# The square root's table and the queries' weights at the head of ScalarE's work in an eight-core cross-attention kernel

## The chip, the cores and the metric

The kernel runs on the eight cores of one Trainium2 chip, the same program on each, with no exchange between them. The time is that of the slowest core, in microseconds (us). The profile is of one execution, and where a text names no core it means core 3, the slowest in that execution.

## The reference, cut to what matters

Each core computes 512 rows of a gated block: attention over 2048 context rows, then a feed-forward part that picks one of 64 units in each of 32 groups.

```python
x = x + tanh(g_xattn) * attention(layernorm(x), ctx, ctx, mask, Wq, bq, Wk, bk, Wv, bv)
x = x + tanh(g_ffn)   * ffn(layernorm(x), m1, m2, mb, w1, w2, b2)
# layernorm: (x - mean) / sqrt(var + eps); attention: 16 heads of 32 columns, softmax over 2048 keys
# ffn: logits = (x @ m1) @ m2 + mb; one unit of 64 kept per group; relu; second product; + b2
```

The change lies in the first projections: the keys of the first 512 context rows, the layer norm of the core's rows, and their queries.

## The kernel before, in words

Every float32 operand of a projection is split into a float16 high part and a float16 low part, and a product is three matmuls (high by high, high by low, low by high). ScalarE writes the high parts, VectorE or GpSimd the low ones. Context comes in four chunks of 512 rows, c0 to c3. Weights and chunks are loaded in halves of 512 KB by SyncE's queue in a fixed order: the keys' weights k and the chunk c0 half by half, then the core's rows x, then two small biases. The queries' weights q go into the place of k, so SyncE sends them only when VectorE has made k's low parts; the values' weights v follow when c0's low parts are made, and the mask and the two gates behind them.

The work of each engine is an order written out by hand. TensorE does the first keys (K0, four groups in four banks of PSUM), then four turned tiles of the normalised rows ("T", 16 transposes against an identity, in the four other banks), then the queries (48 matmuls, L628, in the banks that K0 used), then the first values, and from there a long list of steps (keys, values) between which lie the products that find the softmax's maxima (L677).

ScalarE splits k and c0, half by half (L426). Then it walks the list of steps: it leaves each bank by copying it to float16 with a bias (K: L447, T: L453, Q: L451), and has other work hung between: behind K0's first group the square root of the layer norm (`norm_root`, L138), behind K0's fourth group the split of q, behind the last T the split of v, and later the high parts of the feed-forward weights (L462), which come in by GpSimd's queue and go out to DRAM again ("spill").

VectorE makes the low parts of k and c0, then the statistics of the rows, waits for the root, scales it (L124 to L132), normalises the rows (L545), and then takes the low parts of K0 (L510) and T (L507). GpSimd makes an identity at its start (`ident_ready`), waits until the rows are normalised (`ln_step` at 10), and makes the low parts of q and v (L376). The first transpose on TensorE waits for the same mark.

ScalarE's functions need their table in place: a load of a table stands in the trace where the function asked for is not in the one that is in.

Of the kernel before, what the change touches and what calls it, by code (L numbers as in the profile page):

```python
# [15 lines left out]
F32 = mybir.dt.float32  # L16
F16 = mybir.dt.float16
I32 = mybir.dt.int32
ACT = mybir.ActivationFunctionType
# [3 lines left out]
P = 128  # L23
# [14 lines left out]
GROUPS = H // HG  # L38
# [96 lines left out]
def norm_root(act, n, small, sqrt_done, step):  # L135

    act.wait_ge(step, LN_STEPS * n + 4)
    act.activation(small[:, 1, :], small[:, 0, :], ACT.Sqrt).then_inc(sqrt_done, 1)  # L138
# [12 lines left out]
def project(nc, ctx, arena, ident, banks, x, ctxT, mask, WqT, WkT, WvT, bq, bk, stacks, V, maxima, neg_max, shift, shift_loaded, w1, w2,  # L151
# [6 lines left out]
    K, Q = stacks  # L158
# [16 lines left out]
    def number(kind, c, at):  # L175
        return STEPS.index((kind, c, at))
# [19 lines left out]
    def sb(name, shape, dt):  # L196
        return ctx.enter_context(nc.sbuf_tensor(name, shape, dt))

    def sem(name):
        return ctx.enter_context(nc.semaphore("p_" + name))  # L200
# [18 lines left out]
    stats = sb("stats", [P, ST, 6], F32)  # L219
    moments = sb("moments", [P, 3, ST], F32)  # L220
    small = sb("small", [P, 5, ST], F32)

    loaded = [[sem(f"loaded{i}{h}") for h in range(2)] for i in range(STAGES)]
    consts_loaded = sem("consts_loaded")
# [2 lines left out]
    ident_ready = sem("ident_ready")  # L227
# [7 lines left out]
    ln_step = sem("ln_step")  # L235
    sqrt_done = sem("sqrt_done")
# [21 lines left out]
    def wait_loaded(eng, name, half):  # L258
        n = load_of[name]
        eng.wait_ge(loaded[n % STAGES][half], 16 * (n // STAGES + 1))  # L260
# [5 lines left out]
    def spill_place(n):  # L266
        return part(source(("c1", "c2")[n % SPILL_RING // 2]), n % 2)

    def spill_out(n):

        pair, half = (w_pair["q"], spill_pair)[n % OUT_RING // 2], n % 2
        return pair[:, :, half * HALF:(half + 1) * HALF, :]

    def part(tensor, half):
        return tensor[:, half * HALF:(half + 1) * HALF, :]

    def source(name):
        return stage[load_of[name] % STAGES]

    def split_to(name, pairs, w):  # L280
        return pairs[:, PAIR[name]] if name[0] == "c" else w[name]

    def hi_buffer(kind, c):
        return 2 if kind == "Q" else c % 2
# [6 lines left out]
    def bank_of(n):  # L291

        return banks[:, RING + n % RING if STEPS[n][0] == "T" else n % RING, :]

    def sets_of(c):
        return [i for i, item in enumerate(SETS) if item[0] == c]
# [118 lines left out]
    def scalar(act):  # L415
        def split(name, halves=range(2)):

            if name == "c1":
                act.wait_ge(bank_filled, number("Q", 0, GROUPS - 1) + 1)
            elif name == "c2":  # L420
                act.wait_ge(bank_filled, number("V", 0, ST - 1) + 1)
            elif name == "c3":
                act.wait_ge(bank_filled, number("V", 1, ST - 1) + 1)
            for half in halves:
                wait_loaded(act, name, half)
                act.activation(part(split_to(name, pair_h, w_h), half), part(source(name), half), ACT.Copy  # L426
                               ).then_inc(split_hi, 1)

        def leave(n):

            kind, c, at = STEPS[n]
            bank = bank_of(n)
            if kind == "K" and c >= 2 and at == 0:
                act.wait_ge(high_stored[f"K{c - 2}"], HIGHS)
            if kind == "K" and c >= 2:
                act.wait_ge(set_filled, 2 * (sets_of(c - 2)[-1] + 1))
            act.wait_ge(bank_filled, n + 1)
            if kind == "V":
                if c == 2:
                    act.wait_ge(spread_ready, 1)  # L440
                if c == 3:
                    act.wait_ge(low_stored["K2"], LOWS)
                    act.wait_ge(low_stored["K3"], LOWS)
                act.activation(V[:, c * ST + at, :], bank, ACT.Copy).then_inc(values_out, 1)
                return
            if kind == "K":
                ins = act.activation(out_h[:, hi_buffer(kind, c), at, :], bank, ACT.Identity, bias=bk_f[:, at:at + 1])  # L447
            elif kind == "Q":
                if at == 0:
                    act.wait_ge(bias_ready, 1)  # L450
                ins = act.activation(out_h[:, hi_buffer(kind, c), at, :], bank, ACT.Identity, bias=bq_s[:, at:at + 1])  # L451
            else:
                ins = act.activation(pair_h[:, PAIR["x"], at, :], bank, ACT.Copy)  # L453
            ins.then_inc(hi_done, 1)

        def spill_hi_of(n):

            act.wait_ge(spill_loaded[n % SPILL_RING], 16 * (n // SPILL_RING + 1))

            if n >= OUT_RING:  # L460
                act.wait_ge(spill_stored[n % OUT_RING], 16 * (n // OUT_RING))
            act.activation(spill_out(n)[:, 0], spill_place(n), ACT.Copy).then_inc(spill_hi, 1)  # L462

        for half in range(2):
            split("k", [half])
            split("c0", [half])
        act.wait_ge(consts_loaded, 16 * 2)
        for n, (kind, c, at) in enumerate(STEPS):
            leave(n)
            if (kind, c, at) == ("K", 0, 0):  # L470
                norm_root(act, 0, small, sqrt_done, ln_step)
            if (kind, c, at) == ("K", 0, GROUPS - 1):
                split("q")
            if (kind, at) == ("T", KT - 1):
                split("v")
            if (kind, at) == ("Q", GROUPS - 1):
                split("c1")
            if (kind, c, at) == ("V", 0, ST - 1):
                split("c2")
            if (kind, c, at) == ("V", 1, ST - 1):  # L480
                split("c3")
            if (kind, c, at) == ("K", 2, 0):
                act.wait_ge(gates_loaded, 16 * 2)
                act.activation(gate[:, 1, :], gate[:, 0, :], ACT.Tanh)
            if n in SPILL_STEPS:
                spill_hi_of(SPILL_STEPS.index(n))
# [85 lines left out]
    def tensor(pe):  # L572
# [118 lines left out]
        for n in range(FIRST_SET, len(STEPS)):  # L691
            step(n)

    return Stage(sync, gpsimd, scalar, vector, tensor, {
        "bank_filled": bank_filled, "steps": len(STEPS), "values_out": values_out, "set_free": set_free,
        "rows_stored": rows_stored, "rows": 16 * ROW_DMAS, "high_stored": high_stored, "highs": HIGHS,
# [809 lines left out]
def build(nc, x, ctxT, mask, g_attn, g_ffn, WqT, bq, WkT, bk, WvT, bv, m1, m2, mb, w1, w2, b2, out):  # L1506
    with ExitStack() as ctx:
        def sb(name, shape, dt):
# [14 lines left out]
        gate = sb("gate", [P, 2, 2], F32)  # L1523
        arena = sb("arena", [P, ARENA // 2], F16)
        projected = project(nc, ctx, arena, ident, banks, x, ctxT, mask, WqT, WkT, WvT, bq, bk, (K, Q), V, maxima, neg_max, shift,
                            shift_loaded, w1, w2, w_spilled, spill_stored, g_attn, g_ffn, gate)
        x_f = carve(arena, AT_SPILL, (ST, D), F32)
# [93 lines left out]
```

## Time and profile before

| what | value |
|---|---|
| median of 3 runs | 431.11 us (431.06 to 431.54) |
| the profiled execution's own time | 430.39 us |
| its span on the slowest core (core 3) | 428.2 us |
| spans of the eight cores | 424.6 to 428.2 us |
| TensorE busy | 401.5 us, 94% |
| VectorE, GpSimd, ScalarE busy | 79%, 57%, 50% |
| TensorE's share of the chain that ended last | 78% |

The execution's own time is 2.2 us longer than the span of its slowest core: what lies outside the first and the last instruction. A busy TensorE is not one at its peak, since the ends of matmuls are modelled; what counts below is where it waits and for whom.

### The profile page before, as it was taken

The page shows a single profiled execution, that of the slowest core. Times are in us where ns is not written, and L with a number is a line of the kernel's source. Part 1 is how long each engine was busy: PE and PEld are TensorE (multiplying, and loading weights), DVE is VectorE, ACT ScalarE, POOL GpSimd, SP SyncE. Part 2 cuts the span into 40 slices and gives each one's busy share as a digit, 9 for nine tenths or more (in the row PEclk, how much of TensorE's full clock was granted, in tenths as well). Part 3 has the DMA queues.
Part 4 walks back from the last instruction along what each step waited for, and adds up shares of the span by engine and source line. Part 5 has one row for each costly group of instructions (what it writes and reads, how often), then busy time and mean ns, then how long its engine had stood idle before and what let it go on. Part 6 is the DMA issues. An engine that isn't in the chain of part 4 may idle for free.

```text
span 428.2 us, 5970 instructions; the slowest of 8 cores (424.6 to 428.2 us)
## 1 busy us (share of the span) xinstructions
PE 401.5 (94%) x2124; PEld 145.2 (34%) x2124; DVE 337.0 (79%) x663; ACT 212.4 (50%) x369; POOL 244.9 (57%) x124
## 2 busy tenths in 40 slices
PE   1989999999999999999999999999979499999996
PEld 0444334334432222222222222222264254444443
DVE  2667898899889898888889888668567879797841
ACT  4464433843348677676766766898920111111100
POOL 1074385899856989989989898988820010101000
PEclk9999999999999999999999999999998699999999
DMA  7979999969985700600006000451001122223230
GB/s 215 286 203 242 255 145 308 332 224 322 350 277 155 237 4 1 182 16 2 0 7 192 0 2 0 100 147 52 23 4 24 26 49 49 51 50 75 49 75 24
DMA packets 41261, 50.90 MB, mean 119 GB/s; under 512 B 20096, under 2 KB 29968, under 8 KB 40976
## 3 DMA queue, kind: packets, MB, share of 16 engines
q1 hardware_dynamic: 36624, 33.75, 30.8%
q0 software_dynamic: 4608, 16.78, 12.4%
q8 instruction: 17, 0.28, 0.3%
q14 instruction: 12, 0.10, 0.1%
HBM read 29.11 MB, written 9.44 MB: 90 GB/s over the span
## 4 chain that ended last, share of the span: by engine, by line
PE 78%; DVE 10%; DMA 6%; ACT 3%; issue 2%; POOL 1%; SPq 0%; DVEq 0%; ACTq 0%
PE banks L1052 14%; PE banks L1039 13%; PE banks L145 11%; PE banks L147 10%; PE banks L146 10%; PE banks L1015 8%; DMA arena<-in_w 4%; PE banks L1058 4%; DVE maxima L938 2%; PE banks L677 2%; PE banks L646 2%; PE banks L628 2%; DVE banks L519 2%; DMA arena<-in_ctxT 2%; POOL arena L394 1%
## 5 line engine op out<-in xcount | busy, mean ns | idle before, releaser
L905 ACT ACTIVATE arena<-banks 128x512 f32<-128x512 f32 x256 | 134.8, 599 | 43.8 <-PE banks L1039 42.4
L938 DVE TENSOR_REDUCE maxima<-banks 128x1 f32<-128x512 f32 x144 | 93.3, 686 | 17.4 <-PE banks L1015 16.7
L1039 PE MATMUL banks<-Q_stack,K_stack 98*128 98x512 f16 x256 | 84.1, 382 | 0.6 <-DMA Q_stack<-shift 0.4
L519 DVE CUSTOM_DVE_ANT_0 banks<-banks,arena 128x512 f32<-128x512 f32 x112 | 73.9, 722 | 5.8 <-PE banks L677 5.8
L1052 PE MATMUL banks<-arena,V 128*32 128x512 f32 x512 | 69.0, 604 | 0.6 <-ACT arena L891 0.6
L1208 POOL TENSOR_TENSOR V<-V,arena 128x512 f32<-128x512 f32 x4 | 5.1, 1266 | 100.3 <-PE banks L147 100.3
L856 POOL TENSOR_TENSOR arena<-arena 128x1536 f32<-128x1536 f32 (+1 forms) x16 | 50.9, 3179 | 17.9 <-ACT arena L905 17.9
L1015 PE MATMUL banks<-K_stack,Q_stack 97*128 97x512 f16 x144 | 55.2, 383 | 1.9 <-DVE maxima L938 1.0
L956 DVE TENSOR_TENSOR banks<-banks,arena 128x512 f32<-128x512 f32 (+1 forms) x59 | 48.2, 818 | 9.9 <-ACT arena L905 9.6
L1039 PEld LDWEIGHTS banks<-Q_stack,K_stack 98*128 98x128 f16 x256 | 22.6, 97 | 88.0 <-ACT arena L905 70.2
L861 POOL TENSOR_TENSOR arena<-arena 128x1536 f32<-128x1536 f32 (+1 forms) x16 | 50.9, 3180 | 2.3
L866 POOL TENSOR_TENSOR arena<-arena 128x1536 f32<-128x1536 f32 (+1 forms) x15 | 48.5, 3233 | 2.1
L1228 ACT ACTIVATE arena<-arena 128x512 f16<-128x512 f32 x15 | 9.4, 630 | 74.2 <-DVE arena L1343 74.2
L145 PE MATMUL banks<-arena 128*128 128x512 f16 x120 | 45.8, 381 | 0.0
L146 PE MATMUL banks<-arena 128*128 128x512 f16 x120 | 45.5, 379 | 0.0
L147 PE MATMUL banks<-arena 128*128 128x512 f16 x120 | 45.5, 379 | 0.0
L376 POOL TENSOR_TENSOR arena<-arena 128x1024 f16<-128x1024 f32 x10 | 21.1, 2149 | 34.5 <-ACT arena L426 34.5
L394 POOL TENSOR_TENSOR arena<-arena 128x1024 f16<-128x1024 f32 x16 | 35.0, 2186 | 9.7 <-ACT arena L462 9.5
L145 PE MATMUL banks<-K_stack,arena 128*128 128x512 f16 (+1 forms) x80 | 27.0, 347 | 1.5 <-DVE K_stack L1291 1.5
L146 PE MATMUL banks<-K_stack,arena 128*128 128x512 f16 (+1 forms) x80 | 27.1, 347 | 0.0
L147 PE MATMUL banks<-K_stack,arena 128*128 128x512 f16 (+1 forms) x80 | 27.1, 347 | 0.0
L145 PE MATMUL banks<-K_stack 128*128 128x512 f16 x64 | 25.3, 396 | 0.0
(139 smaller groups left out, 519.3 us busy)
## 6 DMA issues: line engine op xcount, KB each, us to landing
arena<-in_w POOLq DMA_DIRECT2D x16, 512.0 KB, 11.4
w_spilled<-arena POOLq DMA_DIRECT2D x16, 512.0 KB, 9.1
K_stack<-w_spilled SPq DMA_DIRECT2D x6, 1024.0 KB, 9.7
arena<-in_ctxT SPq DMA_DIRECT2D x8, 512.0 KB, 7.6
K_stack<-arena SPq DMA_DIRECT2D x32, 128.0 KB, 7.5
K_stack<-V SPq DMA_DIRECT2D x16, 128.0 KB, 7.0
arena<-w_spilled SPq DMA_DIRECT2D x2, 1024.0 KB, 13.4
arena<-in_WkT SPq DMA_DIRECT2D x2, 512.0 KB, 5.7
```

Of the source, the lines that this page charges most:

```text
L145: pe.matmul(out, lh, rh, start=start and k == tiles[0], stop=False)
L146: pe.matmul(out, lh, rl, start=False, stop=False)
L147: last = pe.matmul(out, ll, rh, start=False, stop=stop and k == tiles[-1])
L519: dve.tensor_tensor_reduce(out=bank, in0=bank, in1=mask_b[:, c * N:(c + 1) * N], scale=1.0, scalar=LOWEST, op0=ALU.add, op1=ALU.max, accum ...
L856: pool.tensor_tensor(total[:, 0:own], probs[0, 0][:, 0:own], probs[0, 1][:, 0:own], ALU.add).then_inc(pool_summed, 1)
L861: pool.tensor_tensor(total[:, 0:own], total[:, 0:own], probs[1, 0][:, 0:own], ALU.add).then_inc(pool_summed, 1)
L866: pool.tensor_tensor(total[:, 0:own], total[:, 0:own], probs[1, 1][:, 0:own], ALU.add).then_inc(pool_summed, 1)
L905: act.activation(probs[u % 2, jj][:, h, :], banks[:, score_bank(SCORES * u + q), :], ACT.Exp).then_inc(exp_done, 1)
L938: dve.tensor_reduce(maxima[:, g, column:column + 1], bank, AX_X, ALU.max).then_inc(slot_free, 1)
L1015: pe.matmul(bank, Q[0:ONE_ROW, g, h, s * P:(s + 1) * P], K[0:ONE_ROW, h, c, g, :], start=True, stop=True).then_inc(slot_filled, 1)
L1039: pe.matmul(banks[:, score_bank(n), :], K[0:ROWS, h, j // ST, g, j % ST * P:(j % ST + 1) * P], Q[0:ROWS, g, h, :], start=True, stop=True). ...
L1052: last = pe.matmul(banks[h * W:(h + 1) * W, O_BANK, :], V[:, 2 * p + jj, g * P + h * W:g * P + (h + 1) * W], probs[u % 2, jj][:, h, :], st ...
```

## The change

ScalarE's list alone is edited. One root of one column of the identity is taken at the head of it, so that the root's table is the first that is loaded. The real root and the split of the queries' weights are taken out from between the banks of the first keys, and stand ahead of all of them, behind the splits of k and c0. A tile of one column is added for the result of the first root, which nothing reads.

```diff
@@ project
     small = sb("small", [P, 5, ST], F32)
+    warm = sb("p_warm", [P, 1], F32)
@@ project.scalar
+        act.wait_ge(ident_ready, 1)
+        act.activation(warm[:], ident[:, 0:1], ACT.Sqrt)
         for half in range(2):
             split("k", [half])
             split("c0", [half])
+        norm_root(act, 0, small, sqrt_done, ln_step)
+        split("q")
         act.wait_ge(consts_loaded, 16 * 2)
         for n, (kind, c, at) in enumerate(STEPS):
             leave(n)
-            if (kind, c, at) == ("K", 0, 0):
-                norm_root(act, 0, small, sqrt_done, ln_step)
-            if (kind, c, at) == ("K", 0, GROUPS - 1):
-                split("q")
             if (kind, at) == ("T", KT - 1):
                 split("v")
```

## Rows read from the trace of the kernel before

**Rows 1.** The page, busy time by engine: TensorE's part of the line.

```profile
PE 401.5 (94%) x2124; PEld 145.2 (34%) x2124; DVE 337.0 (79%) x663; ACT 212.4 (50%) x369; POOL 244.9 (57%) x124
```

**Rows 2.** Cores: span and mean granted clock, of two of the eight.

```profile
core 3: 428.2 us, clock 0.988
...
core 5: 426.9 us, clock 0.992
```

**Rows 3.** Waits, first 130 us: who waited for whom, total, times, longest (us).

```profile
PE banks L596 <- DVE arena L545: 1.5, 1, 1.5
...
PE banks L677 <- DVE maxima L519: 0.8, 3, 0.4
```

**Rows 4.** Timeline of ScalarE, core 3: start, length, instruction, idle time before it.

```profile
0.74 1.28 ACT L426 ACT_TABLE_LOAD   x1 [0.74 <-PEq L1614]
4.27 1.06 ACT L426 ACTIVATE arena<-arena 128x1024 f16<-128x1024 f32 x1 [2.24 <-DMA arena<-in_WkT]
...
18.19 0.69 ACT L447 ACTIVATE arena<-banks,bk_f 128x512 f16<-128x512 f32 x1 [5.18 <-PE banks L147]
18.89 1.28 ACT L138 ACT_TABLE_LOAD   x1
20.19 0.20 ACT L138 ACTIVATE small<-small 128x4 f32<-128x4 f32 x1
20.30 1.25 ACT L447 ACTIVATE arena<-banks,bk_f 128x512 f16<-128x512 f32 x2
22.01 0.69 ACT L447 ACTIVATE arena<-banks,bk_f 128x512 f16<-128x512 f32 x1 [0.46 <-PE banks L147]
22.59 1.99 ACT L426 ACTIVATE arena<-arena 128x1024 f16<-128x1024 f32 x2
24.49 2.05 ACT L453 ACTIVATE arena<-banks 128x512 f16<-128x512 f32 x4
```

**Rows 5.** Timeline of VectorE, core 3, around the root.

```profile
17.38 0.16 DVE L116 SCALAR_TENSOR_TENSOR small<-small 128x4 f32<-128x4 f32 x1
20.43 0.18 DVE L124 RECIPROCAL small<-small 128x4 f32<-128x4 f32 x1 [2.88 <-ACT small L138]
```

**Rows 6.** Timeline of TensorE, core 3: the transposes.

```profile
23.50 1.94 PE L596 MATMUL banks<-ident,arena 128*128 128x128 f32 x16 [1.53 <-DVE arena L545]
```

**Rows 7.** Chain that ended last, the queries' part: start, length, what.

```profile
26.59 7.31 PE banks L628 x33
```

**Rows 8.** Load of the queries' weights, second half, core 3: issue and landing.

```profile
L313 SPq DMA_DIRECT2D arena<-in_WqT x1: 469/469/469, 12.5 to 12.5; - x1
...
DMA to landing us min/median/max: 6.2/6.2/6.2
```

**Rows 9.** Timeline of GpSimd, core 3: low parts of q and v.

```profile
23.80 8.39 POOL L376 TENSOR_TENSOR arena<-arena 128x1024 f16<-128x1024 f32 x4 [21.71 <-ACT arena L426]
```

**Rows 10.** Timeline of ScalarE, core 2: K0's last group.

```profile
22.44 0.69 ACT L447 ACTIVATE arena<-banks,bk_f 128x512 f16<-128x512 f32 x1 [0.46 <-PE banks L147]
```

**Rows 11.** Load of the queries' weights, second half, core 2.

```profile
L313 SPq DMA_DIRECT2D arena<-in_WqT x1: 471/471/471, 12.5 to 12.5; - x1
...
DMA to landing us min/median/max: 8.0/8.0/8.0
```

**Rows 12.** Timeline of ScalarE, core 5: K0's last group.

```profile
23.15 0.69 ACT L447 ACTIVATE arena<-banks,bk_f 128x512 f16<-128x512 f32 x1 [0.46 <-PE banks L147]
```

**Rows 13.** Load of the queries' weights, second half, core 5.

```profile
L313 SPq DMA_DIRECT2D arena<-in_WqT x1: 469/469/469, 12.8 to 12.8; - x1
...
DMA to landing us min/median/max: 9.1/9.1/9.1
```

**Rows 14.** Stretch 24 to 26 us, core 3: busy time by engine, clock, DMA share, GB/s.

```profile
24.00:26.00 2.00, 2.00 (x16) 1.38 (x13) 2.00 (x5) 2.00 (x5) 2.00 (x2) 1.00 0.22 78
```

**Rows 15.** Timeline of ScalarE, core 3, near 82 us.

```profile
81.58 1.06 ACT L462 ACTIVATE arena<-arena 128x1024 f16<-128x1024 f32 x1 [0.65 <-DMA arena<-in_w]
82.55 0.67 ACT L447 ACTIVATE arena<-banks,bk_f 128x512 f16<-128x512 f32 x1
```

## Prediction, made before the change was run

> **What bounds the kernel now.** I read the busy times first: TensorE is busy for 401.5 us, 94% [rows 1], so time can only be won where it waits. The waits of the first 130 us name two places where it does once its work has begun: 1.5 us in front of the transposes, for the normalised rows, and 0.8 us in three pieces in front of the maxima's products, for VectorE [rows 3]. The timelines around the first of these then show the cause, step by step.
>
> On core 3 VectorE has the variance ready at 17.38 + 0.16 = 17.54 [rows 5]. ScalarE is idle by then, waiting for the bank of the first keys (5.18 us idle), because that bank stands ahead of the root in its list. It leaves the bank (18.19 to 18.88), loads the root's table (18.89, 1.28 us) and takes the root (20.19 to 20.39) [rows 4]. VectorE goes on at 20.43 [rows 5], and the transposes start at 23.50, 3.07 us after that; TensorE had finished the keys at 23.50 - 1.53 = 21.97 [rows 6].
>
> A second delay lies behind it and is no idle time in front of the transposes. ScalarE leaves K0's last bank at 22.01, splits q (22.59, 1.99 us for two halves), and only then leaves the four turned tiles: 24.49 + 2.05 = 26.54 [rows 4]. The chain that ended last shows TensorE going through 33 matmuls of the queries without a break from 26.59 [rows 7]: the last turned tile's high part is what starts that stretch. So the figure to forecast is when that last tile leaves ScalarE. From K0's last bank to it are 26.54 - 22.01 = 4.53 us.
>
> **The change part by part.** *The warm root.* One activation of 0.20 us (the real root's row, with four columns instead of one) and the table load of 1.28 us, which is there today too, at 0.74. Both end before the first half of k arrives: ScalarE is idle 2.24 us there [rows 4]. If the load were put behind the wait for the identity, the 2.04 us that remain would still cover most or all of its 1.28. Nothing is added. Identity and Copy run after the root's table is in without a further load (20.30, 22.59, 24.49 in rows 4), so one load goes away: 1.28 us off ScalarE's stretch between K0's first and second bank.
>
> *The root ahead of the first bank.* ScalarE now waits for the variance, not the bank. Queued behind that wait are the split of q and K0's first bank, due at 18.19. The root runs 17.6 to 17.8, VectorE goes on at 17.84, 2.59 us earlier, and the rows are ready at 23.50 - 2.59 = 20.91. That is before TensorE ends the keys (21.97), so the 1.53 us vanish and the transposes follow the keys at once.
>
> *The split of q ahead of the banks.* It costs 1.99 us as before, but now in front of K0's banks, and it must wait for its weights. Their second half is sent at 12.5 and lands 6.2 later, at 18.7 [rows 8]. So the split ends at about 18.75 + 1.06 = 19.8, and K0's banks follow one each 0.56 to 0.58 us (two take 1.25 against 0.69 for one): the fourth could leave from 19.8 - 0.1 + 3 x 0.57 = 21.4, so it leaves when it is full, at 22.01, as now. The turned tiles follow at 22.59 and end 2.05 later, at 24.64 instead of 26.54: **1.90 us earlier** on core 3. The later K0 banks harm nobody: VectorE takes their low parts only after the rows, and TensorE needs their banks only for the queries.
>
> On other cores the weights land later. The new end of the last tile is the later of (K0's last bank + 0.58 + 2.05) and (end of the split + 2.2 + 2.05). Core 2: landing 12.5 + 8.0 = 20.5, split ends 21.6, last tile 25.85, against 22.44 + 4.53 = 26.97 now: 1.12 earlier [rows 10, 11]. Core 5: landing 12.8 + 9.1 = 21.9, split ends 23.0, last tile 27.25, against 23.15 + 4.53 = 27.68: 0.43 earlier [rows 12, 13].
>
> ScalarE's list taken in strict order is what makes this: a row shows it, for at 81.58 it waits 0.65 us for a transfer and the bank's leaving behind it follows only at 82.55 [rows 15]. The Trainium skill says so of ScalarE's queue too ("TensorE: Matmul & The Clock Gate", the table at its head: strict first in, first out, where TensorE may reorder weight loads), and it speaks against moving work that waits for a transfer in front of work that does not; without it all cores would gain the 1.90 and the sum would be 429.2, and the row of this kernel agrees with it.
>
> *GpSimd.* Its low parts of q, 8.39 / 4 = 2.1 us a half [rows 9], start when the rows are ready: on core 3 20.91 instead of 23.80, done at about 25.1. TensorE wants them after the 16 first products, of which 13 lie behind the last tile: 24.7 + 13 x 0.22 = 27.6 (7.31 / 33 = 0.22 each). Covered by 2.5 us; on core 5 done by 23.0 + 4.2 = 27.2 against 27.25 + 2.9 = 30.1.
>
> *Transfers.* Nothing moves on SyncE's queue. The load of c1 waits for the last transpose and the store of K0 for its low parts, so both start about 1.5 us earlier on core 3. The transfer engines have room for that: their share is 0.22 in 24 to 26 us [rows 14].
>
> **The sum.** TensorE's later work follows from the queries on without a wait but the 0.8 us, so what the queries gain goes to the end. In the profiled execution core 3 would end at 428.2 - 1.9 = 426.3 and core 5 at 426.9 - 0.43 = 426.5 [rows 2]; with the 2.2 us outside the span (430.39 - 428.2) it would take 428.7 instead of 430.39, 1.7 less. But which core ends last differs from one execution to the next, and the profiled one is 0.7 below the median of 431.11. I take the mean of the three worked cores, (1.90 + 1.12 + 0.43) / 3 = 1.15, off the median: **430.0 us**. The bounds are 1.90 off (429.2) and 0.43 off (430.7).
>
> **The rivals.** *A core with late weights sets the end.* Then the time falls by 0.43 as on core 5: 430.7, not to be told from no change (0.2%, 0.86 us, is about what a measurement of this kernel can tell). For it: the core with the late start has late weights too. Against: core 3, the last one here, has early ones.
>
> *Slower: the weights land later than the old order needed them.* The place is the split of q on ScalarE, with K0's banks queued behind it. It breaks even where the landing is 4.53 - 4.25 - 1.1 = -0.82, that is 0.82 us before K0's last bank leaves: 22.33 on core 5, which has 21.9. Each us beyond costs one. If the last core's weights came later by as much as core 5's do after core 2's (1.4 us), the last tile would leave at 28.65 instead of 27.68, 1.0 later: 432.1. Against it: none of the cores that I worked out is past the point.
>
> *The gain is given back near 82 us.* There ScalarE waits for a transfer of feed-forward weights ahead of a bank's leaving [rows 15], and TensorE loses the 0.8 us. If these transfers kept their old times, TensorE would come 1.9 us earlier and wait that much longer on core 3: 431.1. Against it: the transfers are set off by ScalarE's own steps, which come earlier, and the share of 0.22 shows where the room is.
>
> **How the numbers follow.** Forecast (0.9 to 2.0 less) 0.62; late weights on the last core 0.24; given back at 82 us 0.08; slower 0.06. So faster 0.62, same 0.24 + 0.08 = 0.32, slower 0.06. The range reaches up to 431.1, which takes in the second and third case, and down to 429.0: 1.90 off, and a part of the 0.8 us that may go with other transfer times.
>
> **What would show it.** Right: one table load in the first 70 us of ScalarE, at its head; the root near 17.8; no wait of TensorE for the rows (L545) in front of the transposes; the turned tiles leaving straight behind K0's banks; the queries' unbroken stretch beginning about 24.7 on a core with early weights, and on one with late weights at landing + 5.3. Wrong: ScalarE waiting long for q's weights, with all four K0 banks full behind it; a wait of TensorE for GpSimd's low parts of q; or a longer wait near 82 us than 0.8.

## Result, and the profile after

Over 20 executions of each kernel the median was 429.93 us with the change and 431.28 us before. The ratio is 0.9972, with a 95% interval of 0.9964 to 0.9981: about 1.2 us faster, against 1.15 forecast. (Executions in which a whole die ran slower count in none of the ratios and in none of the medians further down; without them the two medians here are 429.90 and 431.25.) The same kernel was measured twice more, beside other kernels and on two different chips: 0.9957 (0.9932 to 0.9983) and 0.9985 (0.9967 to 1.0002).

In the profiled execution core 2 was the last, with a span of 428.1 us. The change moves line numbers by one to three: L426 is now L427, L447 L448, L453 L454, L596 L598, L628 L630. ScalarE's timeline on core 2 answers to [rows 4] (start, length, instruction, idle time before it):

```profile
0.74 1.28 ACT L467 ACT_TABLE_LOAD   x1 [0.74 <-PEq L1616]
2.04 0.20 ACT L467 ACTIVATE p_warm<-ident 128x1 f32<-128x1 f32 x1
...
18.07 0.21 ACT L138 ACTIVATE small<-small 128x4 f32<-128x4 f32 x1 [4.65 <-DVE small L116]
18.52 1.06 ACT L427 ACTIVATE arena<-arena 128x1024 f16<-128x1024 f32 x1 [0.25 <-DMA arena<-in_WqT]
20.35 1.06 ACT L427 ACTIVATE arena<-arena 128x1024 f16<-128x1024 f32 x1 [0.77 <-DMA arena<-in_WqT]
21.32 2.40 ACT L448 ACTIVATE arena<-banks,bk_f 128x512 f16<-128x512 f32 x4
23.59 2.07 ACT L454 ACTIVATE arena<-banks 128x512 f16<-128x512 f32 x4
```

The first root takes 0.20 us in idle time, and there is no second load of a table. The real root waits for the variance (L116), not for a bank. Both halves of the split wait for their weights, and all four banks of K0 leave behind it without a pause: they were held up. The turned tiles follow at once and end at 25.66, which is 5.3 us after the second half's weights (20.35).

TensorE's timeline on the same core, which answers to [rows 6], and the chain from the last tile on, which answers to [rows 7]:

```profile
22.38 2.28 PE L598 MATMUL banks<-ident,arena 128*128 128x128 f32 x16
24.48 13.21 PE L630 MATMUL banks<-arena 128*128 128x512 f16 x48
```

```profile
25.02 0.65 ACT arena L454
...
25.72 8.32 PE banks L630 x31
```

No wait stands in front of the transposes, and the unbroken part of the queries begins at 25.72, behind the last tile. But 31 matmuls took 8.32 us, 0.27 each, where 33 took 7.31 before, 0.22 each [rows 7]. The stretches of that time say why (busy time by engine, then granted clock, DMA share, GB/s):

```profile
9.00:21.00 12.00, 11.34 (x42) 4.69 (x43) 9.42 (x23) 4.63 (x6) 0.00 (x0) 1.00 0.98 267
21.00:23.00 2.00, 2.00 (x13) 1.24 (x11) 1.30 (x4) 2.00 (x4) 1.68 (x1) 0.94 0.94 314
23.00:37.00 14.00, 13.90 (x59) 6.34 (x58) 5.82 (x9) 6.23 (x11) 6.77 (x4) 0.81 0.88 223
37.00:39.00 2.00, 2.00 (x13) 0.79 (x11) 2.00 (x4) 1.65 (x3) 0.00 (x0) 0.95 1.01 198
```

For 14 us TensorE had 0.81 of its clock, while it was busy without a gap (13.90 of 14). That is neither of its two levels, 2.4 GHz (1.00) and 1.2 GHz (0.50). All eight cores had such a stretch in this execution, 15 us long on cores 0 to 3 and 5 to 7 us on cores 4 to 7, beginning between 18 and 23 us. In the profile of before no core had one. Whether the change brings it was the first thing to be settled.

What the change is to shorten is the time on TensorE from the end of the first keys to the end of the queries. Before it was 14.5 us on all eight cores. On core 3 the keys end at 21.97 [rows 6], and the queries at 25.27 + 11.21 = 36.48:

```profile
25.27 11.21 PE L628 MATMUL banks<-arena 128*128 128x512 f16 x48
```

In the second profile of the changed kernel (below), where the clock stayed at 1.00, core 4 shows what the change gives when nothing disturbs it. The keys end at 22.82, and the queries 12.78 us later, at 35.60:

```profile
22.82 1.91 PE L598 MATMUL banks<-ident,arena 128*128 128x128 f32 x16
24.57 11.03 PE L630 MATMUL banks<-arena 128*128 128x512 f16 x48
```

In this first profile it is 14.7 to 15.3 us on cores 0 to 3, and 12.9 and 13.0 on cores 7 and 5, which were back at 1.00 from 27 us on. Over the eight cores the mean is 14.5: in this one execution the stretch at 0.81, and on core 4 a pause of 1.58 us in front of the queries with the clock at 0.50 behind it, took back what the change had won.

### The profile page after: what moved, and what is told of

The parts are those of the page before. It is cut to its first block, busy times and chain, and to the rows that moved or that the text cites. A ratio compares the mean times of both kernels' runs of the same rounds, so it can differ in the third digit from the quotient of the medians.

```text
span 428.1 us, 5970 instructions; the slowest of 8 cores (424.9 to 428.1 us)
## 1 busy us (share of the span) xinstructions
PE 403.0 (94%) x2124; PEld 145.8 (34%) x2124; DVE 337.0 (79%) x663; ACT 211.6 (49%) x369; POOL 245.0 (57%) x124
## 4 chain that ended last, share of the span: by engine, by line
PE 86%; DVE 8%; ACT 2%; DMA 2%; issue 1%; SPq 0%; DVEq 0%; ACTq 0%
PE banks L1054 14%; PE banks L1041 13%; PE banks L145 13%; PE banks L146 12%; PE banks L147 12%; PE banks L1017 8%; PE banks L1060 4%; PE banks L679 3%; PE banks L630 3%; DVE maxima L940 2%; PE banks L648 2%; DMA arena<-in_ctxT 2%; DVE arena L1338 1%; PE banks L1410 1%; PE banks L1427 1%
```

## Experiments

All ratios are to the kernel before, run beside the others on the same chip. There were three such sets, each on one chip; the medians of before were 430.45, 431.21 and 430.55 us in them.

### The kernel before, again

No edit.

> The kernel before, unchanged. The profile of the changed kernel shows something that the kernel before did not: the granted clock of TensorE lies at 0.81 for 7 to 14 us between 18 and 37 us on every core. Theory A (the unbroken work brings it: TensorE no longer pauses for 1.5 us in front of the transposes): here the clock stays 1.00 until 126 us on all cores, as in the profile of before. Theory B (it belongs to the execution, not to the order of the work): cores with 0.81 show up here too. The time should be that of before within 0.1%.

Measured: ratio 0.9984 (0.9960 to 1.0009). The same kernel came out 0.16% lower than itself, so a ratio of that size is not to be told from none. The clock was 1.00 from 9 to 42 us on all eight cores, and the wait in front of the transposes was 1.52 to 1.53 us on all eight, as in [rows 6]. As the expectation is worded, this is theory A's result: no core with 0.81 showed up. It cannot rule theory B out, since one execution need not have the stretch.

### The root early, the split where it was

```diff
+        act.activation(warm[:], ident[:, 0:1], ACT.Sqrt)
         ...
+        norm_root(act, 0, small, sqrt_done, ln_step)
         ...
-            if (kind, c, at) == ("K", 0, 0):
-                norm_root(act, 0, small, sqrt_done, ln_step)
             if (kind, c, at) == ("K", 0, GROUPS - 1):
                 split("q")
```

> The table and the root first, but the split of the queries' weights left behind the first keys' fourth bank. Theory of the prediction (the last turned tile's leaving on ScalarE sets the queries): the transposes start 1.5 us earlier and wait for nothing, but the tiles still leave behind the split, 4.5 us after the fourth bank, so the time is that of before within 0.3 us (431.0 to 431.6). Rival (the wait in front of the transposes is what counts): 1.5 us less than before, 429.8. By theory A of the clock it stays 1.00, since TensorE pauses some 1.4 us between the transposes and the queries.

Measured: 430.75 against 430.45, ratio 1.0003 (0.9982 to 1.0024). No gain, as the theory said, though the wait in front of the transposes is gone. TensorE on core 3 shows where it went:

```profile
21.91 1.91 PE L599 MATMUL banks<-ident,arena 128*128 128x128 f32 x16
25.32 12.95 PE L631 MATMUL banks<-arena 128*128 128x512 f16 x48 [1.50 <-ACT arena L454]
```

The 1.5 us stand in front of the queries now, where TensorE waits for the first turned tile, still queued behind the split. What was wrong is the clock: on cores 2, 3, 6 and 7 it fell to 0.50, the lower level, for 3 to 4 us behind this pause, on the other four it did not. The same stretch on core 3 and on core 1, which had a pause of 1.50 us at 25.31 too (core 3 first):

```profile
27.00:31.00 4.00, 4.00 (x13) 1.45 (x12) 0.69 (x2) 1.53 (x2) 4.00 (x3) 0.57 0.93 277
```

```profile
27.00:31.00 4.00, 4.00 (x20) 1.78 (x19) 0.69 (x2) 1.52 (x2) 4.00 (x3) 1.00 0.97 267
```

Core 3 got 13 matmuls through where core 1 got 20, and its 48 matmuls of the queries took 12.95 us against 11.26 on core 1:

```profile
25.31 11.26 PE L631 MATMUL banks<-arena 128*128 128x512 f16 x48 [1.50 <-ACT arena L454]
```

So a pause between transposes and queries can cost more than itself. The fall of the clock is a second cause for the missing gain, so the time alone does not show that the root by itself gains nothing. The cores that kept 1.00 do: from the end of the keys to the end of the queries they took 14.4 to 14.7 us, against 14.5 before. With the fall it was 16.4.

### The split early, the root where it was

```diff
+        split("q")
         ...
             if (kind, c, at) == ("K", 0, 0):
                 norm_root(act, 0, small, sqrt_done, ln_step)
-            if (kind, c, at) == ("K", 0, GROUPS - 1):
-                split("q")
```

> The split of the queries' weights ahead of the first keys' banks, but no table load ahead and the root left behind the first bank. Theory of the prediction: the root comes about 1.5 us later than before (behind the split, the bank and the table load), the rows and transposes with it, and the last turned tile leaves 0.5 to 1.2 us later than before: 431.8 to 432.5. Rival (the split's place alone makes the gain): 1.9 us less than before, 429.4. Clock by theory A: 1.00, since TensorE pauses longer than before in front of the transposes.

Measured: 435.21, ratio 1.0113 (1.0076 to 1.0149), 4.8 us slower: the sign as the theory said, but several times its size and beyond the range given. ScalarE and TensorE on core 7, the last:

```profile
20.47 1.06 ACT L427 ACTIVATE arena<-arena 128x1024 f16<-128x1024 f32 x1 [0.36 <-DMA arena<-in_WqT]
21.43 0.67 ACT L448 ACTIVATE arena<-banks,bk_f 128x512 f16<-128x512 f32 x1
22.12 1.28 ACT L138 ACT_TABLE_LOAD   x1
23.42 0.21 ACT L138 ACTIVATE small<-small 128x4 f32<-128x4 f32 x1
```

```profile
26.72 3.65 PE L597 MATMUL banks<-ident,arena 128*128 128x128 f32 x16 [3.73 <-DVE arena L546]
30.16 11.68 PE L629 MATMUL banks<-arena 128*128 128x512 f16 x48
```

The weights' second half came at 20.47, so the root came 3.2 us later than in [rows 4] (23.42 against 20.19), not 1.5, and TensorE paused 3.73 us. All eight cores then ran at 0.50 for 3 to 7 us: the 16 transposes took 3.65 us instead of 1.94. The two orders of the change therefore do not add up from single parts: without the early root the early split loses.

### A half of the split behind each of the first two banks

```diff
+        norm_root(act, 0, small, sqrt_done, ln_step)
         act.wait_ge(consts_loaded, 16 * 2)
         for n, (kind, c, at) in enumerate(STEPS):
             leave(n)
+            if kind == "K" and c == 0 and at < 2:
+                split("q", [at])
```

(With the first root at the head, as in the change.)

> Table and root first as in the change, but each half of the split of the queries' weights behind one of the first keys' first two banks, so that weights which land late hold up at most two banks, and the split lies in ScalarE's idle time between the banks. Theory of the prediction (late weights cost 0.6 to 1.5 us on some cores): the last turned tile leaves within 2.7 us of the fourth bank on nearly all cores, 1.9 us less than before in place of a mean of 1.2 to 1.3: 0.3 to 0.7 us below the changed kernel, 429.2 to 429.6. Rival (the landing matters on no core that ends last): the same as the changed kernel, 429.9. By theory A of the clock 0.81 shows up here on all cores.

Measured: 428.62, ratio 0.9954 (0.9933 to 0.9975), below the range given. ScalarE on core 3:

```profile
19.03 0.20 ACT L138 ACTIVATE small<-small 128x4 f32<-128x4 f32 x1 [4.57 <-DVE small L116]
19.14 0.67 ACT L448 ACTIVATE arena<-banks,bk_f 128x512 f16<-128x512 f32 x1
19.71 1.04 ACT L427 ACTIVATE arena<-arena 128x1024 f16<-128x1024 f32 x1
20.66 0.68 ACT L448 ACTIVATE arena<-banks,bk_f 128x512 f16<-128x512 f32 x1
21.23 1.05 ACT L427 ACTIVATE arena<-arena 128x1024 f16<-128x1024 f32 x1
22.17 1.26 ACT L448 ACTIVATE arena<-banks,bk_f 128x512 f16<-128x512 f32 x2
23.31 2.07 ACT L454 ACTIVATE arena<-banks 128x512 f16<-128x512 f32 x4
```

Neither half waits, since the weights have landed by then, and each fills time in which ScalarE had waited for the next bank (0.46 us of such idle time stands in [rows 4]). So it is on seven of the eight cores. On core 5 the first half waited 1.20 us for its weights, and TensorE 0.72 us in front of the queries:

```profile
20.28 1.06 ACT L427 ACTIVATE arena<-arena 128x1024 f16<-128x1024 f32 x1 [1.20 <-DMA arena<-in_WqT]
```

```profile
24.64 11.26 PE L631 MATMUL banks<-arena 128*128 128x512 f16 x48 [0.72 <-ACT arena L454]
```

The clock stayed at 1.00 from 9 to 44 us on all eight cores, so theory A's 0.81 is not there, although on five of them TensorE's work is as unbroken as in the changed kernel.

### The changed kernel again, and the variant beside it

No edits.

> The changed kernel, unchanged. Theory A of the clock (its order of the work brings the stretch at 0.81): 0.81 for 7 to 14 us between 18 and 37 us again, on most cores, and a ratio of 0.997 to the kernel before. Theory B (the stretch belongs to the execution or the chip): 1.00 there, as in the variant with the split between the banks, and then the change gains more than in its first measurement, 0.995 to 0.996, or the variant has the stretch here too.

> The variant with a half of the split behind each of the first two banks, again, to stand beside the changed kernel on one chip. Theory (late weights cost the changed kernel 0.6 to 1.5 us on some cores): 0.4 to 0.8 us below the changed kernel. Rival (the lower time of its first measurement came from the chip's clock alone): the two agree within 0.2 us.

Measured: 430.03 for the changed kernel, ratio 0.9957 (0.9932 to 0.9983), and 428.80 for the variant, ratio 0.9922 (0.9889 to 0.9955). The variant is 1.2 us below, more than the 0.4 to 0.8 expected, though the two intervals overlap. No core of either had the stretch at 0.81: theory B holds, the order of the work does not bring it by itself. What does is not shown.

The last core of the changed kernel here, core 2 (429.8 us), shows what late weights cost. ScalarE, TensorE, and the stretch behind the pause:

```profile
21.48 1.06 ACT L427 ACTIVATE arena<-arena 128x1024 f16<-128x1024 f32 x1 [0.67 <-DMA arena<-in_WqT]
22.45 2.40 ACT L448 ACTIVATE arena<-banks,bk_f 128x512 f16<-128x512 f32 x4
24.73 2.07 ACT L454 ACTIVATE arena<-banks 128x512 f16<-128x512 f32 x4
```

```profile
25.48 12.68 PE L630 MATMUL banks<-arena 128*128 128x512 f16 x48 [1.75 <-ACT arena L454]
```

```profile
25.00:30.00 5.00, 4.40 (x11) 1.43 (x12) 3.26 (x6) 3.69 (x6) 3.13 (x3) 0.66 0.73 231
```

Weights at 21.48, last tile at 24.73 + 2.07 = 26.80, again 5.3 later. TensorE paused 1.75 us, the clock fell to 0.50 (0.66 is the mean of these 5 us), and the queries took 12.68 us. The other seven cores, with weights at 20.6 or before and pauses of 0.57 us or less there, kept 1.00.

### The change without the first root

```diff
-        act.wait_ge(ident_ready, 1)
-        act.activation(warm[:], ident[:, 0:1], ACT.Sqrt)
```

> The change without the first root: the root's table is then loaded when ScalarE comes to the real root. Theory B of the load (a load does not wait with its instruction, as the first load of every profile stands at 0.74 us, long before its data): it falls into ScalarE's idle time between the last split of c0 (13 us) and the variance (17.5), the root comes when it does now, and the time is that of the changed kernel within 0.2 us. Theory A (the load stands behind the wait): root and rows come 1.3 us later, at 22.2 instead of 20.9, TensorE waits 0.2 to 0.4 for them, and the last turned tile leaves 0 to 1 us later: 0.2 to 0.8 above the changed kernel.

Measured: 430.36 against the changed kernel's 430.03, ratio to before 0.9971 (0.9943 to 0.9999). The medians differ by 0.3 us, a little more than theory B's 0.2, and well inside the intervals, so the time does not decide between the theories. The trace does, for theory B of the load. ScalarE on core 3:

```profile
13.13 1.28 ACT L138 ACT_TABLE_LOAD   x1
17.68 0.21 ACT L138 ACTIVATE small<-small 128x4 f32<-128x4 f32 x1 [3.27 <-DVE small L116]
```

The load runs at 13.13, behind the last split of c0, and only the root itself waits for the variance. On the other seven cores the load stands at 12.4 to 14.2, and the root waits for the variance on each. The first root buys nothing that can be measured.

### The queries' weights sent later

```diff
         sp.wait_ge(split_lo["k"], 2)
-        load("q")
         sp.wait_ge(split_lo["c0"], 2)
         load("v")
+        load("q")
```

(In the changed kernel.)

> The change with the queries' weights sent behind the values' weights, so about 2.7 us later (15.2 instead of 12.5), landing near 22 to 23 us. Theory (the split at the head of the banks passes lateness on: the last turned tile leaves at landing + 5.3 us): it leaves near 27.5 to 28.5, 1 to 2 us later than in the kernel before, and TensorE pauses 3 us or more between the transposes and the queries, in which its clock can fall to 0.50 and cost 1 to 2 us more: 1.0 to 4 us above the kernel before, 432 to 435. Rival (the split's place matters only through ScalarE's work, not its wait): the time of the changed kernel.

Measured: 437.06, ratio 1.0110 (1.0072 to 1.0147): 4.7 us slower by the ratio, 5.8 by the medians, and beyond the range given by either. ScalarE, TensorE and a stretch on core 3, the last (435.3 us):

```profile
27.74 1.06 ACT L427 ACTIVATE arena<-arena 128x1024 f16<-128x1024 f32 x1 [0.28 <-DMA arena<-in_WqT]
28.70 2.41 ACT L448 ACTIVATE arena<-banks,bk_f 128x512 f16<-128x512 f32 x4
30.98 2.08 ACT L454 ACTIVATE arena<-banks 128x512 f16<-128x512 f32 x4
```

```profile
31.75 13.41 PE L630 MATMUL banks<-arena 128*128 128x512 f16 x48 [6.95 <-ACT arena L454]
```

```profile
27.00:38.00 11.00, 6.25 (x16) 2.15 (x17) 5.12 (x8) 7.67 (x12) 8.12 (x4) 0.53 0.72 232
```

The mechanism is the one named: the last tile ends at 33.06, 5.3 us after its weights. Its size was underrated twice. The weights' second half came at up to 27.7 us, not 22 to 23: on core 3 it was sent at 17.8, not 15.2, and took 10.0 us to land, against 5.2 to 6.0 for the two halves on that core in the first profile of the change. Why it took longer is not shown. And behind the pause of 6.95 us the clock was at 0.50 until after 37 us.

### The split between the banks without the first root, and the change beside it

```diff
+        norm_root(act, 0, small, sqrt_done, ln_step)
         ...
-            if (kind, c, at) == ("K", 0, 0):
-                norm_root(act, 0, small, sqrt_done, ln_step)
-            if (kind, c, at) == ("K", 0, GROUPS - 1):
-                split("q")
+            if kind == "K" and c == 0 and at < 2:
+                split("q", [at])
```

> The split between the banks, the root in front of them, and no first root at the head. Theory (the table's load falls into ScalarE's idle time near 13 us; what pays is the order alone): the time of the variant with the first root, 1.8 to 3.3 us below the kernel before (ratio 0.992 to 0.996), with one load of a table near 13 us. Rival (the load delays something on some core): 0.5 us or more above that variant.

> The changed kernel beside it, on the same chip: 0.6 to 1.5 us above the variant without the first root, if late weights are what the change still loses; equal if not.

Measured: 428.86 with a ratio of 0.9972 (0.9946 to 0.9999), and 429.76 for the changed kernel with 0.9985 (0.9967 to 1.0002). The variant's ratio lies above the range given. It is 0.9 us below the changed kernel by the medians and 0.6 by the ratios, as expected, but the intervals overlap: this set alone does not separate the two. Nor did the changed kernel gain more here than at first, though its profile has no stretch at 0.81. The variant with the first root had lower ratios (0.9954 and 0.9922), but in other sets, so whether the first root matters in this order is open. Core 3 was the last of the changed kernel (428.9 us), for a third reason. ScalarE near 84 us, TensorE's wait, and the stretch behind it:

```profile
84.42 1.06 ACT L463 ACTIVATE arena<-arena 128x1024 f16<-128x1024 f32 x1 [3.96 <-DMA arena<-in_w]
```

```profile
88.95 0.39 PE L679 MATMUL banks<-arena 32*128 32x512 f16 x3 [1.66 <-DVE maxima L521]
```

```profile
88.00:93.00 5.00, 3.89 (x13) 1.38 (x14) 4.66 (x15) 0.57 (x1) 4.70 (x5) 0.71 0.71 245
```

Here ScalarE waits 3.96 us for a transfer of feed-forward weights, with a bank behind it, and TensorE loses 1.66 us in one piece, twice what core 3 lost there in the profile of before [rows 3, 15]. The clock then falls to 0.50 (0.71 is the mean of 5 us). But such a wait is not the change's own. In the repeated profile of the kernel before, core 1 has one too, with the clock at 0.50 behind it, and it is the last there with 430.8 us:

```profile
83.93 0.39 PE L677 MATMUL banks<-arena 32*128 32x512 f16 x3 [1.65 <-DVE maxima L519]
```

The medians of the spans over all cores, in place of the last core alone, put the kernels in one order in every set: in the second the spans are 426.8 us before, 425.6 with the change, 425.1 with the variant; in the third 426.6, 425.7 and 425.35 (variant without the first root); in the first 426.6 and 425.2 (before and variant), and 426.75 with the root alone.

The profiles show where the variants differ. There are three of the changed kernel and three with the split between the banks, 24 cores each. ScalarE waited for the queries' weights on 15 cores with the change and on one with the split between the banks. TensorE then waited for the turned tiles in front of the queries on 7 cores (0.19 to 1.75 us) and on one (0.72 us).

## Why the prediction was right, point by point

**What bounds the kernel** was read rightly. The wait that the view shows (1.5 us for the rows) was not the one to win back: the root alone moved that wait to the queries and gained nothing (1.0003, and 14.4 to 14.7 us from keys to queries on the cores that kept their clock). The last turned tile's leaving from ScalarE sets the queries, as the prediction's second step said. "Without a wait but the 0.8 us" was read from the first 130 us alone and does not hold: further on TensorE waits on every core of either kernel, 1.50 us near 320 us and 5.4 to 5.8 us near 336. These waits come with it, so they do not take the gain. From the end of the queries to the end of the span the median over the cores is 389.8 us before (two profiles) and 390.3 with the change (second and third): a part of the gain is lost there.

**Which core ends last** differs from one execution to the next, as the prediction says, and it is not the queries that decide it. Core 5's queries ended last in the profile of before, at 37.6 us, and core 3's at 36.5. Core 3 was the last because it alone had the 0.8 us, and because its clock alone fell to 0.50 behind the 1.50 us near 320 (0.72 is the mean of 6 us):

```profile
319.00:325.00 6.00, 4.97 (x25) 2.34 (x26) 4.47 (x13) 0.43 (x2) 0.00 (x0) 0.72 0.00 0
```

**Landing + 5.3 us** held to 0.1 us on the cores shown, where all four banks left behind the split without a pause: 20.35 to 25.66, 21.48 to 26.80, 27.74 to 33.06. Where the last bank came later than the split, as on core 5 of the first profile (weights at 18.96, last bank leaving at 22.68), the bank set the tile (25.38), as the rule of the later of the two says. The forecast of 1.15 as a mean of cores with early and late weights agrees with 1.2 and 0.9 between the medians of the spans in the second and third sets. That the last core's median moved by as much (1.2 in the first measurement) is in part luck: the stretch at 0.81 and the falls of the clock that pick the last core are in no term of the sum, and each is worth as much as the gain. The step that stands on the last core of one execution (1.7 us less) did not come out in that execution, whose last core was another one and ran at 0.81; the profiled executions' own times, 430.39 and 430.31, hardly differ.

**The rows ready before the keys end** held in the first profile of the change (no wait in front of the transposes on any core). In the second, cores 0, 3 and 7 waited 0.64, 1.24 and 0.20 us for them, in the third core 4 waited 1.22. There the prediction's step failed and most of the gain with it: on core 3 of the second profile 14.2 us from the keys to the queries' end, against 14.5 before and 12.8 on core 4. Core 3 still ended first of the eight, at 423.7 us, since its keys had ended at 20.46, 0.9 us or more before those of any other core.

**The first root.** Its price of nothing was right, but the saving that I put down to it (1.28 us off ScalarE between two banks) is the work of moving the real root: without the first one the load falls into idle time by itself.

**The slower rival** was named rightly (late weights, with the banks behind them) and priced too low: besides 1 us for each us of lateness it has the clock's fall behind the pause, which I had not reckoned with. On core 2 of the second profile the last tile left some 0.5 us later than the old order would give (its keys ended at 21.8, and 21.8 + 4.53 = 26.3), but the time from the keys to the queries' end was 16.4 us, 1.9 more than before. With the weights sent later the kernel is 4.7 to 5.8 us slower than before. In the change as it is, the pause with the fall showed on two cores of 24: this one, and core 4 of the first profile (1.58 us).

**Given back near 82 us** was thought unlikely. A long wait there decided one profiled execution of the change out of three (1.66 us on its last core), but also one of the two of the kernel before (1.65 us), so it is not shown that the change brings it. The share of 0.22, which the prediction took for room, is that of 2 us on one core: the same core has 0.85 in the 2 us before. That the gain reaches the end on most cores is seen from the medians; how often a core falls out is not known.

**What stays open** is the stretch at 0.81 in the first measurement. The mean granted clock of the changed kernel's executions was 0.987 there and 0.991 in the two later sets, so most of them had lost clock. Whether the runs of before beside them had it too is not recorded, so it is open whether the 0.9972 shows too small a gain.

## What to carry to other kernels

A wait that an engine shows in front of one step may be covered by a queue behind it: find the instruction that the next long stretch follows, and count what stands in front of that one on its engine. Work that waits for a transfer belongs in the gaps between work that is already due, in pieces that fit, and not at the head of the list: in the gaps it held TensorE up on one core of 24, while at the head lateness past the last bank was passed on. The medians of the spans put this at 0.35 to 0.5 us here; the ratios of the last cores do not separate the two orders. A table's load ran ahead of the wait of its function (13.13 us against 17.68), so a dummy call could pay only where the engine has no idle time in front. And where a gain of one microsecond is sought, the last core of one execution is a poor witness: compare the same stretch on every core.

## What the runs showed of the hardware

TensorE's clock fell to the lower of its two levels, 0.50, behind pauses that looked alike: with a pause of 1.50 us in front of the queries on four of the six cores that had one, with 1.58 and 1.75 on the one core each that had it, and with 2.7 us or more on all 16 cores of two kernels; with 1.52 to 1.53 us in front of the transposes on none of 16 cores. Near 320 us every core of all twelve profiles pauses for 1.50 us, and there it fell on 25 of 96. The Trainium skill ("TensorE: Matmul & The Clock Gate", "What's actually happening") says that the window over which TensorE's activity is watched runs freely and is not reset when the kernel starts; that the same pause had both results agrees with it.

The stretch at 0.81 is a third value. The same page of the Trainium skill, "Seeing it yourself", tells of a limit on the current that takes a whole die to 13/16 of the clock, 0.81. The number agrees, and so does that it lasted 15 us on each of cores 0 to 3 and ended on them within 2 us. On cores 4 to 7 it began some 3 us earlier on two cores than on the other two. That it holds while the load lasts, as the Trainium skill has it, does not agree: TensorE was as busy after it (2.00 of 2.00 us on core 2 in 37 to 39 us, clock back to 0.95 and then 1.00), and two other profiles of the same kernel have no such stretch.
